# Second weight buffer and ScalarE casts woven between evictions, in the V and output projections

**Profile.** How to read it: one execution, slowest core, us unless ns; L and a number is a source line. 1 busy time by engine, 2 the same in 40 slices (tenths; PEclk the granted TensorE clock), 3 DMA queues, 4 the chain that set the end, 5 groups by cost and what they waited for, 6 DMA issues and landing times.

```text
span 9192.0 us, 104449 instructions; the slowest of 8 cores (9074.3 to 9192.0 us)
## 1 busy us (share of the span) xinstructions
PE 7538.1 (82%) x35618; PEld 3609.3 (39%) x35618; DVE 1933.9 (21%) x3400; ACT 2989.3 (33%) x4868; POOL 1193.6 (13%) x2068
## 2 busy tenths in 40 slices
PE   4489869999999998999899999999999994555570
PEld 3344323443443443443343444443444443444320
DVE  4355300111111111111111111111111113444205
ACT  3322213343333433433333433433433432333221
POOL 0023221111111111111111111111111110000001
PEclk6589979999999999999999999999999995555685
DMA  2143224454554554644654554554644642000127
GB/s 62 33 107 96 71 76 118 127 156 124 138 145 129 147 134 123 154 131 121 170 139 128 148 136 121 156 129 121 157 125 123 162 113 100 24 28 26 42 70 260
DMA packets 1072723, 1072.80 MB, mean 117 GB/s; under 512 B 47812, under 2 KB 924868, under 8 KB 1061060
## 3 DMA queue, kind: packets, MB, share of 16 engines
q1 hardware_dynamic: 918998, 550.10, 21.6%
q0 software_dynamic: 153216, 516.02, 21.3%
HBM read 994.63 MB, written 71.30 MB: 116 GB/s over the span
## 4 chain that ended last, share of the span: by engine, by line
PE 54%; DMA 26%; issue 6%; ACT 6%; DVE 4%; DVEq 3%; POOL 1%; ACTq 0%; SPq 0%; POOLq 0%
PE psh L797 20%; PE psy L815 17%; DMA w2st<-w 14%; DMA w1st<-w 8%; PE psq L515 5%; PE psv L641 3%; ACT w2bd L749 3%; PE pss L1076 2%; PE psao L928 2%; DVEq L978 2%; ACT w1bf L737 2%; PE pss L950 2%; DVE ptb L988 1%; PE pssc L346 1%; DMA wost<-woT 1%
## 5 line engine op out<-in xcount | busy, mean ns | idle before, releaser
L815 PE MATMUL psy<-w2bd,hT 128*128 128x512 bf16 x12672 | 2931.7, 393 | 403.5 <-ACT w2bd L749 402.7
L797 PE MATMUL psh<-xnT,w1bf 128*128 128x512 bf16 x12672 | 2755.3, 379 | 61.7 <-ACT w1bf L737 60.4
L815 PEld LDWEIGHTS psy<-w2bd,hT 128*128 128x128 bf16 x12672 | 1266.9, 100 | 2058.9 <-issue 690.5
L797 PEld LDWEIGHTS psh<-xnT,w1bf 128*128 128x128 bf16 x12672 | 1235.1, 98 | 1576.4 <-issue 104.2
L719 DVE SCALAR_TENSOR_TENSOR acc<-psy,Gm,acc 128x512 f32<-128x512 f32 x1024 | 769.3, 751 | 4672.3 <-PE psy L815 4672.3
L854 POOL DMA_DIRECT2D w2st<-w x1584 | 848.0, 537 | 5266.9 <-ACT w2bd L760 3085.3
L749 ACT ACTIVATE w2bd<-w2st 128x512 bf16<-128x512 f32 x792 | 494.4, 629 | 2092.9 <-DMA w2st<-w 1342.7
L737 ACT ACTIVATE w1bf<-w1st 128x1024 bf16<-128x1024 f32 x792 | 827.6, 1053 | 542.7 <-DMA w1st<-w 531.7
L774 ACT ACTIVATE hT<-psh,b1c_s 128x512 bf16<-128x512 f32 x792 | 529.5, 678 | 1194.6 <-PE psh L797 1194.3
L928 PE MATMUL psao<-ptb,vs 128*128 128x128 bf16 x1280 | 177.0, 303 | 426.8 <-DVE ptb L988 425.9
L760 ACT ACTIVATE w2bd<-w2st 128x512 bf16<-128x512 f32 x792 | 459.9, 622 | 81.9 <-DMA w2st<-w 78.4
(11 more groups left out here) (111 smaller groups left out, 3390.8 us busy)
## 6 DMA issues: line engine op xcount, KB each, us to landing
w1st<-w SPq DMA_DIRECT2D x792, 512.0 KB, 5.8
w2st<-w POOLq DMA_DIRECT2D x1584, 256.0 KB, 4.1
xb<-x_own SPq DMA_DIRECT2D x32, 1024.0 KB, 5.7
wst<-wqT SPq DMA_DIRECT2D x16, 1024.0 KB, 6.2
wst<-wkT SPq DMA_DIRECT2D x16, 1024.0 KB, 5.9
vst<-wvT SPq DMA_DIRECT2D x64, 256.0 KB, 3.2
acc_d<-acc POOLq DMA_DIRECT2D x16, 1024.0 KB, 12.6
wost<-woT SPq DMA_DIRECT2D x64, 256.0 KB, 3.3
```

The source lines that it names most:

```text
L797: i = t.matmul(psh[gh % 4][:], w1bf[ck % 2][:, dc, :], xnT[:, dc, half * 1024 + g2 * 512: half * 1024 + (g2 + 1) * 512], start=(dc == 0), ...
L815: i = t.matmul(psy[gy % 4][:], hT[:, fc, tile * 128:(tile + 1) * 128], w2bd[gd % 2][:, fc, :], start=(fc == 0), stop=(fc == FCN - 1 and j ...
```

**Timings so far.**

- time, median of 3: 9718.74 us (9431.12 to 9719.58)
- profiled execution, its own time: 9193.51 us
- its span, slowest core: 9192.0 us
- other cores' spans: 9074.3 to 9131.9 us
- PE busy: 7538.1 us (82%), 35618 matmuls
- ACT busy: 2989.3 us (33%)
- POOL busy: 1193.6 us (13%)
- V stage matmuls, first to last start: 1048.7 to 1447.0 us
- output projection matmuls, first to last start: 8633.9 to 8981.4 us
- PE idle behind casts, V / output: 102.3 us / 103.7 us

**Computes.**

```python
xn = _layernorm(x, axis=-1)                      # x: (4, 4096, 2048) fp32
# attention, 16 heads of 128, window 512
q, k, v = heads(xn @ Wq.T), heads(xn @ Wk.T), heads(xn @ Wv.T)
q, k = _apply_rope(q), _apply_rope(k)
attn = softmax(where(keep, q @ k.T * scale, min))
s = (attn @ v).reshape(B, S, D) @ Wo.T
# 2 shared and 16 routed experts (top 4, computed densely), 2048 -> 1408 -> 2048
g = _silu(_L0_ffn_ref(xn, shared_w1, ..., routed_w1, ..., centroids, bias))
out = x + s * g
```

**Modification.** V gets two bf16 weight buffers, indexed by the column block. Its casts move from GpSimd to ScalarE: those of block 0 ahead of everything, those of block `do+1` one after each of the first 16 evictions of block `do`. GpSimd keeps only the stores. In the output projection ScalarE's existing casts are put into the same order. Matmuls, transfers, tile sizes and all other stages are the same.

```diff
-        wvbf = p2.enter_context(nc.sbuf_tensor("wvbf", [128, DC, 512], BF16))
+        wvbf = [p2.enter_context(nc.sbuf_tensor(f"wvbf{i}", [128, DC, 512], BF16)) for i in range(2)]
...
-            for do in range(4):
-                if do >= 1:
-                    for gv in range((do - 1) * NTA, do * NTA):
-                        emit_vw(gv)
-                for dcc in range(DC):
-                    vck = do * DC + dcc
-                    g_.wait_ge(L.sem(f"p2v_wd{vck % 2}"), 16 * (vck // 2 + 1))
-                    if do >= 1:
-                        g_.wait_ge(L.sem("p2v_mm"), NTA * do)
-                    i = g_.tensor_copy(out=wvbf[:, dcc, :], in_=vst[vck % 2][:])
-                    L.inc("p2v_wc", i, 1)
...
+            def vcast(vck):
+                do_, dcc = divmod(vck, DC)
+                s.wait_ge(L.sem(f"p2v_wd{vck % 2}"), 16 * (vck // 2 + 1))
+                if do_ >= 2:
+                    s.wait_ge(L.sem("p2v_mm"), NTA * (do_ - 1))
+                i = s.activation(out=wvbf[do_ % 2][:, dcc, :], in_=vst[vck % 2][:],
+                                 func=AF.Copy)
+                L.inc("p2v_wc", i, 1)
+
+            for vck in range(DC):
+                vcast(vck)
             for gv in range(4 * NTA):
+                do, tt = divmod(gv, NTA)
                 s.wait_ge(L.sem("p2v_mm"), gv + 1)
...
                 i = s.copy(out=vstg[gv % 2][:], in_=psv[gv % 2][:])
                 L.inc("p2v_ev", i, 1)
+                if do < 3 and tt < DC:
+                    vcast((do + 1) * DC + tt)
...
-            for do in range(4):
-                for h2 in range(H):
-                    cwo = do * H + h2
...
-                for gw in range(do * NT, (do + 1) * NT):
...
+            for cwo in range(H):
+                wcast(cwo)
+            for gw in range(4 * NT):
+                do, tile = divmod(gw, NT)
...
+                i = s.copy(out=sstg[gw % 2][:], in_=pss2[gw % 2][:])
+                L.inc("p4w_ev", i, 1)
+                if do < 3 and tile < H:
+                    wcast((do + 1) * H + tile)
```

More of the change, by code:

```diff
@@ L605, in _ @@
             prol(g_)
-            def emit_vw(gv):
+            for gv in range(4 * NTA):
                 do_, tt_ = divmod(gv, NTA)
@@ L613, in emit_vw @@
                 L.inc(f"p2v_vw{gv % 2}", i, 16)
-            for do in range(4):
-                if do >= 1:
-                    for gv in range((do - 1) * NTA, do * NTA):
-                        emit_vw(gv)
-                for dcc in range(DC):
-                    vck = do * DC + dcc
-                    g_.wait_ge(L.sem(f"p2v_wd{vck % 2}"), 16 * (vck // 2 + 1))
-                    if do >= 1:
-                        g_.wait_ge(L.sem("p2v_mm"), NTA * do)
-                    i = g_.tensor_copy(out=wvbf[:, dcc, :], in_=vst[vck % 2][:])
-                    L.inc("p2v_wc", i, 1)
-            for gv in range(3 * NTA, 4 * NTA):
-                emit_vw(gv)
         @block.tensor
@@ L640, in _ @@
                         t.wait_ge(L.sem("p2v_wc"), do * DC + dc + 1)
-                    i = t.matmul(psv[gv % 2][:], xnT_sl(tt, dc), wvbf[:, dc, :],
+                    i = t.matmul(psv[gv % 2][:], xnT_sl(tt, dc), wvbf[do % 2][:, dc, :],
                                  start=(dc == 0), stop=(dc == 15))
@@ L1082, in _, with wcast @@
             prol(s)
-            for do in range(4):
-                for h2 in range(H):
-                    cwo = do * H + h2
[L1086 to L1091, removed]
-                for gw in range(do * NT, (do + 1) * NT):
[L1093 to L1097, removed]
+            def wcast(cwo):
+                do_, h2 = divmod(cwo, H)
+                s.wait_ge(L.sem(f"p4w_wd{cwo % 2}"), 16 * (cwo // 2 + 1))
+                if do_ >= 2:
+                    s.wait_ge(L.sem("p4w_mm"), NT * (do_ - 1))
+                i = s.activation(out=wodb[do_ % 2][:, h2, :], in_=wost[cwo % 2][:],
+                                 func=AF.Copy)
+                L.inc("p4w_wc", i, 1)
+            for cwo in range(H):
+                wcast(cwo)
+            for gw in range(4 * NT):
+                do, tile = divmod(gw, NT)
+                s.wait_ge(L.sem("p4w_mm"), gw + 1)
+                if gw >= 2:
+                    s.wait_ge(L.sem(f"p4w_sw{gw % 2}"), 16 * ((gw - 2) // 2 + 1))
+                i = s.copy(out=sstg[gw % 2][:], in_=pss2[gw % 2][:])
+                L.inc("p4w_ev", i, 1)
+                if do < 3 and tile < H:
+                    wcast((do + 1) * H + tile)
         barrier(["p4w_wd0", "p4w_wd1", "p4w_wc", "p4w_mm", "p4w_ev",
```

**After the run.** The edit saved 2.3% of the run time.

The ratio of the changed kernel's time to that of the kernel before is 0.9771, with a 95% interval of 0.9721 to 0.9821: 2.3% less time (1.8 to 2.8%). The interval straddles the 2% line. On the comparable runs of the kernel before (9181.33 and 9190.26 us, mean 9186 us) it is 210 us, between 164 and 256 us.

A forecast was written before the change was run, and what follows sets the result against it. TensorE was taken to bound the two stages inside column blocks, weight fetches between them. Hiding the turns saves 94 us in V and 97 us in the output projection: 9719 less 191, about 9530 us, range 9210 to 9610 us.

The forecast's parts named there:

- the fetch sets the end between blocks: V and output projection: between column blocks, chained weight fetches, 3.2 us per pair of chunks, each released by a cast, bound time.
- The price of the turns: V's three turns between blocks: 302.3 us less 208 us for 960 matmuls leaves 94 us, half-clock restarts included.
- The same price for the output projection: Output projection's three turns: 263.6 us less 167 us for 768 matmuls leaves 97 us.
- ScalarE has room: In the two changed stages, ScalarE gets 0.6 us more per tile of 3.5 us and can take it.
- leaving GpSimd gives nothing: In V, moving the casts off GpSimd was claimed to bring no further gain.
- The slower way: Late chunk on in-order ScalarE holds back evictions and TensorE; about 9820 us; chance of slower by over 2% 0.03.
- The price of 290 us: Loss if sharing with stores made fetches 10 us: each of 96 casts costs 3 us, against 191 us won.
- The chances: Whole kernel: faster by over 2% 0.40, within 2% 0.57, slower by over 2% 0.03.
- The wide range: Whole kernel: 9210 to 9610 us, wide below because earlier timed runs reached down to 9431 us.
- the 9530 us: Whole kernel: forecast time, 9719 us less 191 us, or 2.0% less.
- The 191 us of the forecast: Whole kernel: summed gain from the turns in V and the output projection, half-clock restarts included.
- small losses are likelier than small extras: Whole kernel: with the forecast on the 2% line, a little less gain was held likelier than a little more.

**Why the prediction was right, and what was sized a little off.**

The main cause of the 2.3% is that the weight chunks of a column block are now fetched and cast while TensorE works on the block before. Before, at each of the three turns between blocks in V, and the three in the output projection, TensorE stood behind a chain of fetches, each released by a cast that came only once the block was over. V took 400 us and takes 305.7 us with the whole change; the output projection took 341.7 us and takes 249.2 us (medians over the cores). The two together are 187 us, 2.0% of the 9186 us of comparable runs before; the timed gain of 2.3% (1.8 to 2.8%), 210 us, holds that, and the remainder of 23 us is smaller than its interval of 46 us either way. On a second chip the whole change took 181 us off (means of two executions after and six before), or 2.0%.

- The step that the fetch sets the end between blocks was right. With casts on ScalarE and two bf16 buffers but all casts after the last eviction of a block, V took 394 to 399 us: no more than 6 us better than before. The order is what opens the chain.
- The price of the turns, worked out as the time from the end of the first long run of matmuls to the end of the last, less 0.217 us for each matmul in it, was 94 us for V. It measured 94 us. Half-clock restarts are in it by construction: in the 30 us of a turn, with TensorE busy for 9 to 12 us of them, the granted clock stood at 0.50, the 1.2 GHz level, and it went back to 1.00, the 2.4 GHz level, in the long run. The Trainium skill, page "TensorE: Matmul & The Clock Gate", section "HAM oscillation — how this bites in real kernels", describes a loop whose few matmuls per step are followed by a longer wait for the next slice by DMA, so that every step starts at the low clock. The trace agrees: on core 7 the clock was 0.50 in the first fill and in all three turns of V before, and after the change in the first fill alone.
- The same price for the output projection was 97 us and measured 92.5 us. This is the term that was mis-sized, by some 4 us: it was read from the slowest core alone, where the third turn took 38.8 us and the other two 31.8 us, and its stage took 347.5 us against a median of 341.7 us. One fetch there took 6.6 us; the longest on the seven other cores took 4.7 us. On that core alone the stage went to 248.1 us, 99 us less. With only the order of ScalarE's work changed, this stage went to 248.7 to 250.6 us.
- That ScalarE has room was right. After the first fill it was 26% busy in the changed V (core 7), and its only waits there were for matmuls.
- That leaving GpSimd gives nothing was right: with the casts woven in but left on GpSimd, V took 303.6 to 306.0 us.
- The slower way, a fetch that comes late and holds up evictions on the engine that works in order, is real but did not occur. The Trainium skill, page "PSUM — Partial Sum Buffer", section "Engine vs sequencer instructions", states that ScalarE's queue is strictly first in, first out. A trace agrees: with each fetch released one cast later, casts on core 2 waited for fetches 43 times and TensorE for evictions 25 times, and V took 349 us. With the change a fetch has 6.9 us, and the longest on any core, in either stage of two executions, took 5.8 us. The price of 290 us put on this way would have needed fetches of 10 us. That price also counted all of a fetch's lateness as lost to TensorE; with the later fetches ScalarE waited 115 us for them, and TensorE only 15.5 us for ScalarE.
- The chances were near even on the two sides of 2%, and the interval of the ratio, 0.9721 to 0.9821, leaves that open too. The wide range served the spread of the timed runs, not a doubt about the mechanism. By the ratio the time is 9496 us, inside it; the plain median of ten runs, 9140.25 us, is below its lower end of 9210 us. That 9496 us lies so near the 9530 us is in part luck, since the interval of the ratio alone is 49 us wide either way on 9719 us.
- The 191 us of the forecast were read from an execution of 9192 us and taken off 9719 us. They are 2.1% of the one and 2.0% of the other, so that on a forecast at the 2% line the choice of the base counts. That small losses are likelier than small extras holds for the two stages, 187 us against 191 us; the timed gain on the first chip came out above both.

**What to carry to other kernels.**

A second buffer hides a load only if some engine, in its own program order, reaches the work that fills it while the first is in use. Look in the trace for a run of "fetch, cast, fetch, cast" between long matmul runs. What reordering is worth is the time from the end of the first long run to the end of the last, less the matmuls in it at their full pace; the turns alone give too little (87.5 of 94 us in V on core 7), since the matmuls right behind a turn were slow as well: in the first 6.6 us behind one the granted clock was 0.59 on average. It didn't matter here whether GpSimd or ScalarE, both mostly idle, did the casts. Count how many tile times a released fetch has before it is needed; two were ample here, and with less than one the same weave lost 44 us of its 94, of which 29 us were in the first fill.

**What the runs showed of the hardware.**

The granted clock differed between cores of one die at the same stage of one execution. In the profiled execution of the changed kernel, V took 367.6 and 366.4 us on cores 0 and 1, and 305.0 and 305.3 us on cores 2 and 3, of the same die. Core 0 by windows, in V:

```profile
1220.00:1500.00 280.00, 278.14 (x1047) 116.03 (x1067) 0.00 (x0) 61.78 (x110) 36.22 (x67) 0.81 0.24 71
```

TensorE is as busy here as elsewhere (99%), but a mean clock of 0.81, between the two levels of 0.50 and 1.00, makes a matmul 278.14/1047 = 0.266 us. In V cores 4 and 5 were as slow as 0 and 1, and later it was the other way round: the output projection took 248.5 to 251.6 us on cores 0, 1, 4 and 5, and 288 to 297 us on the others. In another execution all eight cores ran the dense part of both stages at 1.00, with the same work (V from 1090 to 1340 us, TensorE over 99% busy on each). So neither the change nor the density of matmuls sets it by itself, and what does stays open. Where V ran at this clock both without and with the change, it went from 451 to 460 us down to 363 to 368 us: the saving was 83 to 97 us there too. That fits the idle time behind casts, which was 101 to 109 us on these cores without the change and 102 to 110 us at full clock: the wait for fetches took as long at either clock.
